# Six of layer 1's sixteen weight tiles prepared during the convolution, and eight layer 1 banks moved ahead of the feed-forward block

## The diff under test

1. The list of quantisation jobs of VectorE in the mixer grows from the 16 tiles of W2 to 22 jobs: these and tiles 4, 5, 0, 1, 2, 3 of W1. Their 66 steps are spread over heads 35 to 62 (before: 48 steps over heads 35 to 63). All are stored to DRAM; tiles 0 to 3 also stay in SBUF. The two passes over tile 0 at the mixer's end (`first_ints`) are gone.
2. At the end of the mixer TensorE does banks 0 to 3 of layer 1 for groups 0 and 1 (`fill`), with the last turn back after the fifth; ScalarE adds their bias.
3. In the feed-forward block W1 tiles 4 and 5 are loaded quantised, 0 to 3 later; VectorE quantises tiles 6 to 15. Group 1 trails by 6 banks.
4. The maxima of the first quarter of group 0's hidden values are taken after tile 6 (before: after tile 7, the sixth in the block). Group 0's hidden values are quantised in quarters, and the first tile of layer 2 waits quarter by quarter.
5. The bias of layer 1 and the gate are loaded early in the mixer.

```diff
-LAG = 11
+LAG = 6
+KEPT = 6
+FILL = 4
+JOBS = W_TILES + KEPT
...
+def job_slot(n):
+    return 2 if n == JOBS - 1 else n % 3
...
+def layer1_tile(n):
+    return n - (JOBS - FILL) if n >= JOBS - FILL else n - W_TILES + FILL
...
+    job_heads = heads - scales_head - 2
+    step_heads = [scales_head + 1 + step * job_heads // (3 * JOBS) for step in range(3 * JOBS)]
+    job_steps = [[step for step in range(3 * JOBS) if step_heads[step] == h] for h in range(heads)]
+    fill_banks = [(g, b) for g in range(2) for b in range(FILL)]
...
+        fill_ps = [k_ps[:].rearrange("p n c -> p (n c)").rearrange("p (a r) -> p a r", a=2)]
+        fill_ps += [y_ps[:, 512 * i:512 * i + 512].rearrange("p (a r) -> p a r", a=2) for i in (3, 4)]
...
+            def fill(f):
+                g, b = fill_banks[f]
+                if f == 0:
+                    pe.wait_ge(kk_ready, heads)
...
+                if f == 1:
+                    pe.wait_ge(products_ready, 2 * heads - 1)
+                if g == 0:
+                    pe.wait_ge(job_quant, JOBS - FILL + b + 1)
+                if f >= len(fill_ps):
+                    pe.wait_ge(fill_biased, f - len(fill_ps) + 1)
+                weights = job_out[JOBS - FILL + b].rearrange("p (k o) -> p k o", o=2 * P)
+                for a in range(2):
+                    for k in range(L // P):
+                        mm = nc.tensor.matmul(fill_ps[f % len(fill_ps)][:, a, :], weights[:, k, a * P:(a + 1) * P],
+                                              first_inputs(arena, g)[:, k, :], start=(k == 0), stop=(k == L // P - 1))
+                mm.then_inc(fill_ready, 1)
...
-            turn_back(tiles - 1)
+            for f in range(len(fill_banks)):
+                fill(f)
+                if f == len(fill_banks) // 2:
+                    turn_back(tiles - 1)
...
+            def fill_bias(f):
+                g, b = fill_banks[f]
+                act.wait_ge(fill_ready, f + 1)
...
+                for a in range(2):
+                    c = 2 * b + a
+                    done = nc.scalar.activation(hidden_rows(arena, g)[:, c, :], fill_ps[f % len(fill_ps)][:, a, :], ACT.Identity,
+                                                bias=b1_c[:, c:c + 1])
+                done.then_inc(fill_biased, 1)
...
+            def job_to_ints(n):
...
+                if n < W_TILES:
+                    ints = job_int.rearrange("p (c o) -> p c o", o=L)
+                    raw, inverse = job_raw[slot].rearrange("p (c o) -> p c o", o=L), view(w_inv, L, [(0, 2), (1, L)])
+                else:
+                    dve.wait_ge(inv_kept, 4)
+                    at = layer1_tile(n) * 2 * P
+                    nc.vector.tensor_scalar(w1_scale[:].bitcast(U16), inv_T[:, at:at + 2 * P].bitcast(U16), -1.0, 254.0 * 128,
+                                            ALU.mult, ALU.add).then_inc(job_scale, 1)
...
+                nc.vector.tensor_tensor(ints, raw, inverse, ALU.mult).then_inc(job_ints, 1)
...
+                for step in job_steps[h]:
+                    if step % 3 == 0:
+                        job_to_ints(step // 3)
+                    elif step % 3 == 1:
+                        job_clip(step // 3)
+                    else:
+                        job_quantise(step // 3)
             times_q(heads - 1, 1)
             last_part()
-            first_ints(dve)
             residual(tiles - 1)
...
+            load_raw(KEPT)
+            for j in range(FILL, KEPT):
+                load_kept(j, early_loaded[j - FILL])
+            for j in range(KEPT + 1, KEPT + W_SLOTS):
+                load_raw(j)
...
             sp.wait_ge(last_stored, 32)
+            for j in range(FILL):
+                load_kept(j, late_loaded)
             for j in range(W_TILES // 2):
                 load_layer2(j)
...
                 for k in range(part * n, part * n + n):
+                    if t == 0 and k % quarter == 0:
+                        pe.wait_ge(h_quant, k // quarter + 1)
...
+            for j in range(KEPT, W_TILES):
                 weight_ints(j)
-                if j >= 2:
+                if j > KEPT:
                     weight_quant(j - 1)
                 weight_scales(j)
                 weight_clip(j)
-                if j in (7, 11):
-                    peak(0, j // 4 - 1)
+                if j in (KEPT, 11):
+                    peak(0, 0 if j == KEPT else 1)
             weight_quant(W_TILES - 1)
...
+            def hidden_quantise(g):
+                parts = 4 if g == 0 else 1
+                size = HID // P // parts
+                for i in range(parts):
...
```

More of the change, by code:

```diff
@@ L70, in wait_if_positive, with job_count, mixer_block @@
         eng.wait_ge(semaphore, count)
-def mixer_block(nc, x_t, ctx_e, taps_in, skip_in, g_x, scratch, x1_t, w_m, w2_t, w2_q, ln_w, ln_b, arena, w_inv, rs, shift1,
-                first_loads, last_stored, first_ints, tiles):
+def job_slot(n):
+    return 2 if n == JOBS - 1 else n % 3
+def job_count(n):
+    return sum(job_slot(m) == job_slot(n) for m in range(n + 1))
+def layer1_tile(n):
+    return n - (JOBS - FILL) if n >= JOBS - FILL else n - W_TILES + FILL
+def mixer_block(nc, x_t, ctx_e, taps_in, skip_in, g_x, g_f, b1, scratch, x1_t, w_m, w1_t, w2_t, w1_q, w2_q, ln_w, ln_b, arena,
+                w_inv, rs, shift1, b1_c, gate_f_tanh, last_stored, tiles):
     heads = tiles * TILE_HEADS
@@ L92, in mixer_block @@
     spread_heads = [scales_head + 2 + scales_head % 2 + 2 * i for i in range(4)]
-    w2_heads = heads - scales_head - 1
-    ints_of, clip_of, quant_of = [{scales_head + 1 + (3 * j + i) * w2_heads // (3 * W_TILES): j for j in range(W_TILES)}
-                                  for i in range(3)]
+    job_heads = heads - scales_head - 2
+    step_heads = [scales_head + 1 + step * job_heads // (3 * JOBS) for step in range(3 * JOBS)]
+    job_steps = [[step for step in range(3 * JOBS) if step_heads[step] == h] for h in range(heads)]
+    ints_of, quant_of = [{step_heads[3 * n + i]: n for n in range(JOBS)} for i in (0, 2)]
+    fill_banks = [(g, b) for g in range(2) for b in range(FILL)]
     y_base = -PARTS[0][0] * PAIR % 512
@@ L139, in mixer_block @@
         inv_T = raw_weights(arena, 1).bitcast(BF16)
-        w_raw = w2_raw = [raw_weights(arena, i) for i in (2, 3, 0)]
-        x1_last = raw_weights(arena, 2)[:, L:2 * L]
-        w2_int = arena[:, X_LOADS * L:(X_LOADS + 1) * L].bitcast(I16)
+        w_raw = job_raw = [raw_weights(arena, i) for i in (2, 3, 0)]
+        job_out = [job_raw[job_slot(n)][:, 0:L].bitcast(BF16) for n in range(JOBS - 2)]
+        job_out += [raw_weights(arena, i)[:, L:2 * L].bitcast(BF16) for i in (2, 3)]
+        x1_last = raw_weights(arena, 0)[:, L:2 * L]
+        job_int = arena[:, X_LOADS * L:(X_LOADS + 1) * L].bitcast(I16)
+        w1_scale = sb("w1_job_scale", [P, 2 * P], BF16)
+        gate_f = sb("gate_f", [P, 1], F32)
         ident_bf = sb("ident_bf", [P, P], BF16)
@@ L166, in mixer_block @@
         w_max_ready, w_floor, w_bits, w_inv_ready = sem("w_max_ready"), sem("w_floor"), sem("w_bits"), sem("w_inv_ready")
-        w2_ints, w2_clipped, w2_quant = sem("w2_ints"), sem("w2_clipped"), sem("w2_quant")
-        w2_loaded, w2_stored = ([sem(f"{n}{i}") for i in range(3)] for n in ("w2_raw_loaded", "w2_stored"))
+        job_ints, job_scale, job_clipped, job_quant = sem("job_ints"), sem("job_scale"), sem("job_clipped"), sem("job_quant")
+        job_loaded, job_stored = ([sem(f"{n}{i}") for i in range(3)] for n in ("job_loaded", "job_stored"))
+        ffn_loaded, fill_ready, fill_biased = sem("ffn_const_loaded"), sem("fill_ready"), sem("fill_biased")
         inv_repeated, inv_spread, inv_kept = sem("inv_repeated"), sem("inv_spread"), sem("inv_kept")
@@ L216, in load_w, with load_job, store_job @@
                 sp.dma_start(w_raw[slot], w_m[n]).then_inc(w_loaded[slot], 16)
-            def load_w2(j):
-                if j < 3:
+            def load_job(n):
+                slot = job_slot(n)
+                if n < 3:
                     sp.wait_ge(w_max_ready, 2 * W_TILES)
-                else:
[L222 to L228, removed]
+                elif n == JOBS - 1:
+                    sp.wait_ge(job_ints, JOBS - 1)
+                else:
+                    sp.wait_ge(job_stored[slot], 16 * (job_count(n) - 1))
+                source = w2_t[n] if n < W_TILES else w1_t[layer1_tile(n)]
+                sp.dma_start(job_raw[slot], source).then_inc(job_loaded[slot], 16)
+            def store_job(n):
+                done = last_stored if n == JOBS - 1 else job_stored[job_slot(n)]
+                sp.wait_ge(job_quant, n + 1)
+                sp.dma_start(w2_q[n] if n < W_TILES else w1_q[layer1_tile(n)], job_out[n]).then_inc(done, 16)
             def turn_early(u):
@@ L292, in _ @@
                 if h == maxima_heads[-1] + 1:
[L293 to L296, removed]
-                if h - 1 in quant_of:
[L298 to L304, removed]
+                    for n in range(3):
```

(102 more changed lines are left out.)

130 lines of the change are left out of this document (42 added, 88 removed).

## What the kernel has to compute

```python
def xattn(k, v, q, ssm_kernel, D):            # k = v = ctx, q = layernorm(x), 64 heads of 8 rows
    kv = einsum('bhil,bhjl->bijhl', k, v)
    y = irfft(rfft(kv, 2 * L) * rfft(ssm_kernel, 2 * L))[..., :L] + kv * D
    return einsum('bijhl,bhil->bjhl', y, q)   # L = 1024
def mx_quant(x):                              # blocks of 32 along the contraction
    scale = exp2(floor(log2(max(abs(block)))) - 6)
    return clip(round(block / scale), -128, 127) * scale
def mx_linear(x, W, b):
    return bf16_round(mx_quant(x) @ mx_quant(W).T + b)
def ffn(x):
    h = mx_layernorm(x)
    h = mx_gelu(mx_linear(h, W1, b1))         # 1024 -> 4096
    return bf16_round(x + mx_linear(h, W2, b2))   # 4096 -> 1024
x = x + tanh(g_xattn) * xattn(...)
x = x + tanh(g_ffn) * ffn(layernorm(x))
```

## The kernel as it stood

| | us |
|---|---|
| median of 3 runs | 1971.58 (1971.25 to 1971.68) |
| the profiled execution: time, span | 1971.53, 1969.8 |
| TensorE (PE) busy | 1875.5 (95%) |
| VectorE (DVE) busy | 1654.8 (84%) |
| GpSimd (POOL) busy | 872.0 (44%; all but a little of it in the first 1010 us) |
| ScalarE (ACT) busy | 949.6 (48%) |

### Its profile

How to read it: one execution, slowest core, us unless ns; L and a number is a source line. 1 busy time by engine, 2 the same in 40 slices (tenths; PEclk the granted TensorE clock), 3 DMA queues, 4 the chain that set the end, 5 groups by cost and what they waited for, 6 DMA issues and landing times. The chain is left out here.

```text
span 1969.8 us, 28534 instructions
## 1 busy us (share of the span) xinstructions
PE 1875.5 (95%) x11384; PEld 1474.7 (75%) x11432; DVE 1654.8 (84%) x1919; ACT 949.6 (48%) x1227; POOL 872.0 (44%) x645
## 2 busy tenths in 40 slices
PE   6999999999999999999966997999999999999998
PEld 5988888898888888898854665666777766666773
DVE  5889988999888888898789798899888888898843
ACT  5555556555555655555503542444455444444440
POOL 3888788787889889999930000000000000000000
PEclk9999999999999999999978998999999999999999
DMA  6665556677665665767558312221222121221112
GB/s 236 217 208 169 179 163 202 218 274 245 221 209 174 215 208 175 237 189 220 166 202 312 123 39 75 76 75 54 65 76 76 65 68 51 75 76 44 54 43 75
DMA packets 163749, 287.95 MB, mean 146 GB/s; under 512 B 105952, under 2 KB 105952, under 8 KB 155424
## 3 DMA queue, kind: packets, MB, share of 16 engines
q1 hardware_dynamic: 163616, 286.12, 44.2%
HBM read 218.91 MB, written 42.53 MB: 133 GB/s over the span
## 5 line engine op out<-in xcount | busy, mean ns | idle before, releaser
L328 PE MATMUL y_ps<-kk_hi,slab 128*128 128x352 f32 (+6 forms) x3328 | 892.7, 352 | 28.9 <-DMA slab<-taps_scratch 18.1
L328 PEld LDWEIGHTS y_ps<-kk_hi,slab 128*128 128x128 f32 x3328 | 596.7, 190 | 98.1 <-issue 29.8
L328 PE MATMUL y_ps<-kk_lo,slab 128*128 128x512 f32 (+6 forms) x1664 | 582.3, 350 | 0.0
L985 PE MATMUL acc_ps<-w_T,arena 128*128 128x512 bf16 x2000 | 439.5, 379 | 2.5
L970 PE MATMUL l_ps<-f_xq_T,w_T 128*128 128x256 bf16 x3584 | 398.3, 274 | 15.4 <-ACT arena L1031 10.7
L970 PEld LDWEIGHTS l_ps<-f_xq_T,w_T 128*128 128x128 bf16 x3584 | 352.6, 98 | 61.9 <-ACT arena L1031 11.2
L985 PEld LDWEIGHTS acc_ps<-w_T,arena 128*128 128x128 bf16 x2048 | 200.4, 98 | 238.5
L328 PEld LDWEIGHTS y_ps<-kk_lo,slab 128*128 128x128 f32 x1664 | 315.8, 190 | 34.6
L765 POOL TENSOR_TENSOR terms<-terms 128x768 f32<-128x768 f32 x127 | 334.5, 2634 | 10.0
L1031 ACT ACTIVATE arena<-l_ps,f_b 128x256 bf16<-128x256 f32 x512 | 213.4, 474 | 252.3 <-PE l_ps L970 247.4
L1280 POOL TENSOR_TENSOR f_rstd<-f_var_eps,f_neg_half 128x1 f32<-128x1 f32 x28 | 15.4, 549 | 697.7 <-DVE f_var_eps L1090 697.7
(11 more groups left out here) (130 smaller groups left out, 1880.8 us busy)
## 6 DMA issues: line engine op xcount, KB each, us to landing
slab<-taps_scratch SPq DMA_DIRECT2D x128, 512.0 KB, 4.9
arena<-in_w_m SPq DMA_DIRECT2D x32, 1024.0 KB, 6.2
arena<-x_scratch SPq DMA_DIRECT2D x60, 512.0 KB, 3.8
k_ext<-in_ctx_e SPq DMA_DIRECT2D x64, 384.0 KB, 3.4
arena<-in_w SPq DMA_DIRECT2D x18, 1024.0 KB, 6.5
x_tile<-in_x_t SPq DMA_DIRECT2D x32, 512.0 KB, 4.9
out_t<-arena SPq DMA_DIRECT2D x32, 512.0 KB, 2.6
x_scratch<-x SPq DMA_DIRECT2D x31, 512.0 KB, 3.3
```

The source lines that it names most:

```text
L328: mm = nc.tensor.matmul(y_ps[:, y_base + begin:y_base + end], slab[s][:, half, d * P:(d + 1) * P], kk_part[s][:, begin - d * PAIR:end - d ...
L985: mm = nc.tensor.matmul(acc_ps[s][:, c * 512:(c + 1) * 512], hidden[g % 2][:, k, s * P:(s + 1) * P], w2_T[:, k, c * 512:(c + 1) * 512], st ...
```

## A guess before measuring

TensorE was taken to bound the kernel nearly everywhere, VectorE the stretch from the convolution's end to layer 2. 15 us gained there, 1.5 given back and 4 lost in the convolution net 9.5: 1962 us, range 1953 to 1971.

## Measured

The edit cost 0.7% of the run time.

The changed kernel takes 1986.86 us (median of 4 runs, 1981.45 to 1988.86) where the kernel before took 1971.63: 1.007 of it, with a 95% interval from 1.0048 to 1.0092. It is slower by 15 us. The profiled execution is the fastest of the four: 1981.45 us, a span of 1979.6 us, 9.8 us more than before.

A forecast was written before the change was run, and what follows sets the result against it.

The forecast's parts named there:

- The average still fits, single heads will not; I take 4 us lost: In the convolution, six more VectorE quantisation jobs, about 29 us over 28 heads, were to cost 4 us.
- The six jobs: In the convolution, six more quantisation jobs were to add about 29 us on VectorE over 28 heads.
- The rival: In the convolution, VectorE and GpSimd saturate, 28 heads grow 0.7 us each, 20 us, time 1977; slower overall had 0.08.
- The block boundary: After the convolution, the feed-forward block was to start near 1023 instead of 1015.85, 7 us later.
- the first raw tile: In the feed-forward block, the first raw weight tile was to land 6.5 us after its issue, near 1029.5.
- the maxima: In the feed-forward block, the first maxima, behind tile 6, were to wait an estimated 5 us for their gelu.
- layer 2 began: After the last tile, ready at 1080, eight banks of 15 us were left, so layer 2 starts near 1095.
- The stretch from the end of the convolution to layer 2: Between convolution and layer 2, VectorE sets the time; layer 2 was to start near 1095 instead of 1109.84, 15 us gained.
- given back later: The next group's normalisation was to start behind the hidden quantisation and give back 1.5 us.

## Afterwards

### Why the prediction was wrong

The forecast was 1962 us, from 1953 to 1971, with 0.82 on faster. The kernel takes 1986.9 us, 15 us more than before, and the chance of slower had been put at 0.08.

**The main cause.** In heads 35 to 62 of the convolution VectorE no longer fits beside TensorE. TensorE needs about 15.0 us a head. The changed kernel gives VectorE up to three quantisation steps in a head instead of two, and several of its passes are stretched by GpSimd's adds; a head with three steps takes VectorE 15.7 us or more. TensorE takes the float32 products k_i k_j of a head as a high half, made by ScalarE, and a low half, made by VectorE. Behind a head with three steps the low half of the next products, which needs the high half first (a wait of 0.6 to 1.7 us behind each of the ten such heads), comes too late, and TensorE runs out of work for up to 2.1 us. The 28 heads took 454.1 us instead of 428.1. Two runs show it from both sides. The old kernel with its work unchanged and only its steps placed at the new density took 1991.9 us instead of 1971.2. The changed kernel with all of VectorE's work kept and GpSimd's adds cut short in these heads took 1949.4 us, 37.5 less than the changed kernel, with the 28 heads at 421.8 us.

**The step that failed: "The average still fits, single heads will not; I take 4 us lost".** This was the price put on the six more quantisation jobs in the convolution. The convolution lost 24.2 us in the profiled execution (the end moved from 1004.4 to 1028.5), six times that. The step failed in two places.
- The six jobs were put at 29 us of VectorE, 4.8 us each. That is about their own work: with each instruction at the shortest time of its form, VectorE's work in these heads grew by 27.7 us. Its busy time grew by 40.7 us (366.8 to 407.5, with one step more of the old jobs in them), 6.8 us a job, since a pass costs what it waits for GpSimd as well. The clip takes 0.68 us at its shortest and 1.36 us in the median of the changed kernel.
- VectorE's waits for ScalarE weren't counted. In heads 35 to 54 of the changed kernel VectorE was busy for 292.9 us and waited 14.6 us for ScalarE, 307.5 together, where TensorE needs 301.8 (what these heads took with the adds cut short). So there the average didn't fit either; in all 28 heads the waits were 21.3 us. In the stretch that the forecast rested on (50 us of the old trace, VectorE busy for 46.40, TensorE never idle) the 3.6 us without work were 1.5 us of waiting for ScalarE and 2.0 for TensorE; the first isn't room for work (a step put into this wait in the changed kernel gained nothing). Such a sum isn't the whole criterion, as single heads count: with the clip left out it was 408.9 us for the 28 heads (390.4 + 18.5), under TensorE's 422, and they still took 443.4 us.

**The clock was left out.** After three gaps TensorE's granted clock fell for about 4 us each to its lower level, 1.2 GHz (0.57 on average in one such stretch of 4 us). The same matmuls of these 28 heads were busy for 429.2 us instead of 422.3, 6.9 us that a count of gaps doesn't hold; the granted clock accounts for 4.9 of them.

**The rival was the right one, and still too small.** VectorE and GpSimd saturating, 0.7 us a head, had been priced at 20 us and a time of 1977 (20 us lost beside the 13.5 to be gained behind the convolution make 1978). That is what happened, at 0.93 us a head ((454.1 - 428.1) / 28) in the profiled execution; the median run is 5.4 us slower still. The chance and the size were wrong, not the mechanism: with TensorE idle for only 2.5 us in the old trace for these heads outside the turns back, and VectorE 86% and GpSimd 91% busy, there was little room for more.

**What held.** Behind the convolution the steps came close to their forecasts. The block boundary stood 16.2 us after the convolution's end (18.6 forecast), the first raw tile landed 6.3 us after that (6.5), the maxima waited 6.0 us for the gelu (5, a guess that no row had given), and layer 2 began 15.6 us after the last tile was ready (15). The stretch from the end of the convolution to layer 2 took 89.6 us, where 90.6 had been forecast and the old kernel took 105.5. Of this gain of 15.9 us 1.5 were given back later (1.5 forecast): TensorE waited 6.2 us instead of 4.7 ahead of the next group's layer 1.

**Theories that fell on the way.** That cutting the steps in halves and spreading them evenly would mend it: the same work took 2020.5 us, since twice as many instructions waited for GpSimd (VectorE's busy time went from 407.5 to 458.1 us, of which 12.6 us are the price of more instructions without any waiting). That filling the wait for ScalarE would win it back: with a step put into it the wait was gone and the time was 1987.1 us, as the low half then came later. That the extra loads and stores did it: with the multiply and clip of the six W1 tiles cut to 64 columns and their transfers kept, heads 55 to 62 fell from 128.6 to 119.6 us, and with GpSimd's adds cut short the 28 heads took 421.8 us with every transfer kept.

**What stays open.** Cutting the adds short both frees VectorE and shortens GpSimd's own chain (408.3 to 231.0 us busy). No run tells the two apart fully, but the changed kernel's gaps do so at first hand: of the 19.1 us by which TensorE's gaps grew, 17.3 stand before a head's first products and end with VectorE's low half (2.5 to 19.8 us), and 1.2 before a turn back, which needs GpSimd's sums (3.3 to 4.5 us). And with VectorE's work alone made less, by leaving out the clip, 15.4 us came back while GpSimd was still busy for 403.3 us. What whole steps spread more evenly would cost wasn't run. Nor was it shown why the changed kernel's runs spread over 7.4 us where the old one's spread over 3. With the multiply and clip of the W1 tiles cut, ten runs took from 1970.9 to 1978.6 us, and the four fastest had a mean granted clock of 0.986 to 0.988, the four slowest one of 0.982 or 0.983, which points to the clock without showing it.

### What to carry to other kernels

An engine whose busy time is 86 to 93% beside a full TensorE, as VectorE's here, can have no room when its instructions wait for a neighbour's: add up its own work, its stretching beside the other engine and its waits on the chain, head by head, and compare with TensorE's time for the same head, not with the average of a window. The cost of an added pass is its median in this company, not its shortest time (1.36 and 0.68 us here), and cutting passes in halves multiplied the waits. Moving work of an idle stretch (here 15.9 us won) into a full one is only worth it if the full one really has the time.

### What the runs showed of the hardware

- The clip (VectorE, 128x2048 int16, in SBUF) waits for GpSimd's adds and then runs at full speed. In the changed kernel 19 of 22 started beside an add with 0.17 to 1.68 us of it left, and all 19 ended 0.55 us after the add's end; started without an add beside it, it took 0.68 us. Cut to half the columns, 36 of 44 started beside an add and ended 0.28 or 0.29 us after it. VectorE's passes with both inputs in SBUF stretch too: the low half took 2.55 us at its shortest and 3.35 at its longest. The other way round GpSimd's adds stretch as well: the 768 element add took from 1.86 to 3.83 us in these heads of the kernel before. With GpSimd's adds cut short all 22 clips took between 0.69 and 0.98 us. The Trainium skill says in "SBUF — State Buffer", "Who interferes with whom", that VectorE in a two-port mode, or with two SBUF inputs beside a GpSimd instruction that reads SBUF, shares a port pair with it that is locked for a whole instruction, so that the later one fully blocks; the trace agrees (0.55 us from the add's end to the clip's, however much of the add was left).
- VectorE's multiplications of a PSUM operand with an SBUF one did not stretch: the 768 element one took 0.94 to 0.96 us in all 28 heads of the changed kernel.
- A gap of TensorE of 1.75 us was followed by 4 us at 0.57 of the full clock, and so were two gaps of 2.12 us by about 4 us at the lower level; other gaps of 1.7 to 2.0 us in the same trace were not.
- Light heads didn't repair heavy ones: in the old kernel with all quantisation in heads 35 to 54, heads 55 to 62 took 119.6 us, 0.4 us less than with it spread, while heads 35 to 54 took 22.2 us more.
